# AdaLN block with linear attention and routed experts: per-group gate rows, a later table clear, per-batch norm-2 rows, one expert's weights per turn

## The diff under test

The rows of the first gate are broadcast in four transfers of four batches each into a tile of their own, and POOL multiplies them into Wo in four operations, the first where the single one stood, the others in turns 4, 5 and 6. The zeroing of the table (four DMAs issued by POOL) moves from ahead of the turns into turn 4. The shift and scale rows of the second norm are no longer broadcast for all 16 batches at the start, but one batch per turn, in step 5 of SP, into a ring of four slots. The expert weights are issued one expert (w1 and w2, two DMAs of 256 KB) per turn in the eight turns of the loop, instead of all in turn 6.

```diff
@@ -52,13 +52,15 @@
 LOADS = EARLY
 TRI = 3
 LAST_TURN = BATCHES + STEPS - 1
-LOAD_TURN = 6
 PLAN_TURN = EARLY_BATCHES + STEPS
 REST_TURN = LAST_TURN - 1
 WEIGHT_TURNS = (PLAN_TURN + 1, PLAN_TURN + 1, PLAN_TURN + 2)
 FETCH_TURN = PLAN_TURN + 1
 FETCHES = 4
 PLAN_PARTS = 7
+GROUP = 4
+GROUPS = BATCHES // GROUP
+ZERO_TURN = 4
 AHEAD = 2
 
 LN1_LO, LN2_LO, HEAD_LO, NRM = 0, T, 2 * T, 2 * T + T * HEADS
@@ -165,7 +167,8 @@
         gate_raw = sb("gate_raw", [BATCHES, 2, D])
         gate_abs = sb("gate_abs", [BATCHES, 2, D])
         mod_rows = sb("mod_rows_sb", [BATCHES, 4, D])
-        modB = sb("modB", [P, BATCHES, 3 * D])
+        gateB = sb("gateB", [P, BATCHES, D])
+        modB = sb("modB", [P, RING, 2 * D])
         wo_gate = sb("wo_gate", [P, BATCHES, D])
 
         x_sb = sb("x_sb", [P, BATCHES, T, D])
@@ -267,7 +270,9 @@
         gate_loaded, b1_loaded, b2_loaded = sem("gate_loaded"), sem("b1_loaded"), sem("b2_loaded")
         experts_loaded, b2_moved = sem("experts_loaded"), sem("b2_moved")
         x_loaded = [sem(f"x_loaded{b}") for b in X_FIRST]
-        mod_stored, gate_spread, mod_spread = sem("mod_stored"), sem("gate_spread"), sem("mod_spread")
+        mod_stored = sem("mod_stored")
+        gate_spread = [sem(f"gate_spread{g}") for g in range(GROUPS)]
+        mod_spread = [sem(f"mod_spread{s}") for s in range(RING)]
 
         consts = sem("consts")
         b2_step, b1T_ready, b1T_done = sem("b2_step"), sem("b1T_ready"), sem("b1T_done")
@@ -333,8 +338,9 @@
             sp.wait_ge(mod_done, 2)
             sp.dma_start(mod_dram, mod_rows[:, :, :].rearrange("b j d -> b (j d)")).then_inc(mod_stored, 16)
             sp.wait_ge(mod_stored, 16)
-            sp.dma_start(modB[:, :, 0:D], mod_dram[:, 0:D].partition_broadcast(P)).then_inc(gate_spread, 16)
-            sp.dma_start(modB[:, :, D:3 * D], mod_dram[:, D:3 * D].partition_broadcast(P)).then_inc(mod_spread, 16)
+            for g in range(GROUPS):
+                sp.dma_start(gateB[:, g * GROUP:(g + 1) * GROUP, :],
+                             mod_dram[g * GROUP:(g + 1) * GROUP, 0:D].partition_broadcast(P)).then_inc(gate_spread[g], 16)
             load_x(4)
 
             sp.wait_ge(b2_step, 6)
@@ -348,6 +354,9 @@
                     b, s = t.b(5), t.slot(5)
                     sp.wait_ge(x2_done, b + 1)
                     sp.dma_start(out_b[bass.ds(b, 1)].rearrange("o p t d -> p (o t) d"), x2_sb[:, s, :, :]).then_inc(x2_stored[s], 16)
+                    if not (isinstance(b, int) and b < RING):
+                        sp.wait_ge(h2_done, b - RING + 1)
+                    sp.dma_start(modB[:, s:s + 1, :], mod_dram[bass.ds(b, 1), D:3 * D].partition_broadcast(P)).then_inc(mod_spread[s], 16)
                 if t.live(6):
 
                     b, s = t.b(6), t.slot(6)
@@ -356,8 +365,8 @@
                     sp.dma_start(rows[:, s, :, ROW_G:ROW_G + D],
                                  mod_dram[bass.ds(b, 1), 3 * D:4 * D].partition_broadcast(P).to_broadcast([P, T, D])
                                  ).then_inc(gate_put[s], 16)
-                if at(t, LOAD_TURN):
-                    load_experts()
+                    if t.loop is not None:
+                        load_expert(t.b(8))
                 if at(t, FETCH_TURN):
                     for s in range(RING):
                         sp.wait_ge(scattered[s], 16 * (T * len(range(s, EARLY_BATCHES, RING)) + 1))
@@ -371,13 +380,11 @@
                 row = sp.value_load(first_i[0:1, bass.ds(j, 1)], min_val=0, max_val=EXPERTS * TOKENS - P)
                 sp.dma_start(got[:, s, :].bitcast(U32), table[bass.ds(row, P), :]).then_inc(fetched[s], 16)
 
-            def load_experts():
-
-                sp.dma_start(w1_sb[:, :].rearrange("p (e f) -> p e f", e=EXPERTS),
-                             w1.rearrange("e d f -> d e f")).then_inc(experts_loaded, 16)
-                for ch in range(CH):
-                    sp.dma_start(w2_sb[:, :].rearrange("p (e ch d) -> p e ch d", e=EXPERTS, ch=CH)[:, :, ch, :],
-                                 w2[:, ch * P:(ch + 1) * P, :].rearrange("e f d -> f e d")).then_inc(experts_loaded, 16)
+            def load_expert(e):
+
+                sp.dma_start(w1_sb[:, bass.ds(e * FF, FF)], w1[bass.ds(e, 1)].rearrange("o d f -> d (o f)")).then_inc(experts_loaded, 16)
+                sp.dma_start(w2_sb[:, bass.ds(e * FF, FF)].rearrange("p (ch d) -> p ch d", ch=CH),
+                             w2[bass.ds(e, 1)].rearrange("o (ch f) d -> f (o ch) d", ch=CH)).then_inc(experts_loaded, 16)
 
             turns(sp, turn)
 
@@ -447,15 +454,21 @@
             nc.gpsimd.tensor_copy(b2_part[:, 2, :], b2_rest[:, 1, :]).then_inc(b2_step, 1)
 
 
-            pool.wait_ge(zero_done, 1)
-            for s in range(RING):
-                pool.dma_start(table.rearrange("(e r) w -> r e w", e=EXPERTS)[0:P, s::RING, :],
-                               got[:, 0:1, :].bitcast(U32).to_broadcast([P, EXPERTS // RING, ROW])).then_inc(scattered[s], 16)
+            def clear_table():
+
+                pool.wait_ge(zero_done, 1)
+                for s in range(RING):
+                    pool.dma_start(table.rearrange("(e r) w -> r e w", e=EXPERTS)[0:P, s::RING, :],
+                                   got[:, 0:1, :].bitcast(U32).to_broadcast([P, EXPERTS // RING, ROW])).then_inc(scattered[s], 16)
+
+            def gate_weights(g):
+
+                pool.wait_ge(gate_spread[g], 16)
+                nc.gpsimd.tensor_tensor(wo_gate[:, g * GROUP:(g + 1) * GROUP, :], woT[:, :].unsqueeze(1).to_broadcast([P, GROUP, D]),
+                                        gateB[:, g * GROUP:(g + 1) * GROUP, :], ALU.mult).then_inc(wo_done, 1)
 
             pool.wait_ge(wT_done, 2)
-            pool.wait_ge(gate_spread, 16)
-            nc.gpsimd.tensor_tensor(wo_gate[:, :, :], woT[:, :].unsqueeze(1).to_broadcast([P, BATCHES, D]),
-                                    modB[:, :, 0:D], ALU.mult).then_inc(wo_done, 1)
+            gate_weights(0)
             pool.wait_ge(consts, N_CONST)
 
             def scatter(j, s):
@@ -475,25 +488,30 @@
                     nc.gpsimd.tensor_tensor(
                         gain[:, s % PAIR, :, :], silu_u[:, s % PAIR, :, :].rearrange("p t (h k) -> p (t h) k", k=HD),
                         inv[:, t.slot(0), HEAD_LO:NRM].unsqueeze(2).to_broadcast([P, T * HEADS, HD]), ALU.mult).then_inc(gain_done, 1)
+                if at(t, ZERO_TURN):
+                    clear_table()
+                for g in range(1, GROUPS):
+                    if at(t, ZERO_TURN + g - 1):
+                        gate_weights(g)
                 if t.live(7):
 
                     b, s = t.b(7), t.slot(7)
                     if isinstance(b, int) and b == 0:
-                        pool.wait_ge(mod_spread, 16)
                         for slot in range(RING):
                             pool.wait_ge(scattered[slot], 16)
+                    pool.wait_ge(mod_spread[s], 16 * (t.lap(7) + 1))
                     pool.wait_ge(xn2_done, 2 * b + 2)
                     if not (isinstance(b, int) and b == 0):
                         pool.wait_ge(h2_done, b)
                     nc.gpsimd.tensor_tensor(h2_part[:, :, :], xn2[:, s % PAIR, :, :],
-                                            modB[:, bass.ds(b, 1), 2 * D:3 * D].to_broadcast([P, T, D]), ALU.mult).then_inc(h2_step, 1)
+                                            modB[:, s:s + 1, D:2 * D].to_broadcast([P, T, D]), ALU.mult).then_inc(h2_step, 1)
                     if not (isinstance(b, int) and b < RING):
                         pool.wait_ge(scattered[s], 16 * (T * t.lap(7) + 1))
                     nc.gpsimd.tensor_copy(rows[:, s, :, ROW_TOK:ROW_TOK + 1].rearrange("p t o -> p (t o)"),
                                           token_no[:, bass.ds(b, 1), :].rearrange("p o t -> p (o t)"))
                     pool.wait_ge(h2_step, b + 2)
                     nc.gpsimd.tensor_tensor(rows[:, s, :, ROW_H:ROW_H + D], h2_part[:, :, :],
-                                            modB[:, bass.ds(b, 1), D:2 * D].to_broadcast([P, T, D]), ALU.add).then_inc(h2_done, 1)
+                                            modB[:, s:s + 1, 0:D].to_broadcast([P, T, D]), ALU.add).then_inc(h2_done, 1)
                 if t.live(8):
 
                     b, s = t.b(8), t.slot(8)
@@ -549,7 +567,7 @@
             def first_weights(j):
 
                 sc.wait_ge(plan_done, 1)
-                sc.wait_ge(experts_loaded, 16 * (1 + CH))
+                sc.wait_ge(experts_loaded, 16 * 2 * EXPERTS)
                 e = sc.value_load(expert_i[0:1, j:j + 1], min_val=0, max_val=EXPERTS - 1)
                 nc.scalar.activation(w1_tile[:, j, :], w1_sb[:, bass.ds(e * FF, FF)], ACT.Copy).then_inc(w1_first_done, 1)
 
@@ -1055,6 +1073,8 @@
                         pe.wait_ge(wo_done, 1)
                     else:
                         pe.wait_ge(x2_done, b)
+                    if isinstance(b, int) and b == 2:
+                        pe.wait_ge(wo_done, GROUPS)
```

(2 more changed lines are left out.)

## The program it belongs to

```python
mod = (silu(c) @ wmod).reshape(16, 6, 1, 128)
sa, ca, ga, sb, cb, gb = ...                  # shift, scale, gate, twice; one row of 128 per batch
ga = (2 * (ga >= 0) - 1) * maximum(abs(ga), 0.25)     # gb the same
h = layernorm(x) * (1 + ca) + sa              # x: 16 batches x 256 tokens x 128, float32
x = x + ga * attn(h)                          # linear attention, 16 heads of 8:
    # q, k = relu(proj)/scale, v, u = silu(proj); out = q @ (k^T v); srms_norm(out) * u; @ Wo^T
h = layernorm(x) * (1 + cb) + sb
e = argmax(h @ gate_w); p = softmax(h @ gate_w)[e]    # top-1 of 8 experts
x = x + gb * p * (gelu(h @ w1[e] + b1[e]) @ w2[e] + b2[e])   # w1: 128x512, w2: 512x128
```

## The kernel as it stood

| what | value |
|---|---|
| median of 3 runs | 232.18 us (230.25 to 234.64) |
| the profiled execution: its own time | 231.62 us |
| its span in the trace | 229.8 us |
| mean granted TensorE clock | 0.906 |
| PE, DVE, ACT, POOL busy | 80%, 61%, 60%, 63% |
| DMA moved | 27.24 MB, mean 119 GB/s |

### Its profile

How to read it: one execution, slowest core, us unless ns; L and a number is a source line. 1 busy time by engine, 2 the same in 40 slices (tenths; PEclk the granted TensorE clock), 3 DMA queues, 4 the chain that set the end, 5 groups by cost and what they waited for, 6 DMA issues and landing times.

```text
span 229.8 us, 6167 instructions
## 1 busy us (share of the span) xinstructions
PE 183.7 (80%) x1279; PEld 155.6 (68%) x1280; DVE 140.5 (61%) x812; ACT 138.8 (60%) x445; POOL 144.0 (63%) x169
## 2 busy tenths in 40 slices
PE   1888249999849999998765499799999999999910
PEld 1445146677646777777554398799999999999800
DVE  1777046889949999989999743465344434444300
ACT  2345415888857888998635554465666665666600
POOL 7260441148378778787785866576887777788850
PEclk9999958999999999999955559799999999999965
DMA  5469990199942343453564763326676555533200
GB/s 176 138 173 140 277 330 29 41 365 298 194 153 81 94 91 91 93 96 98 91 98 99 208 170 110 34 28 118 128 129 123 95 96 95 77 34 26 24 1 0
DMA packets 32408, 27.24 MB, mean 119 GB/s; under 512 B 3768, under 2 KB 29936, under 8 KB 32384
## 3 DMA queue, kind: packets, MB, share of 16 engines
q1 hardware_dynamic: 24624, 19.45, 35.9%
q0 software_dynamic: 7472, 7.39, 16.8%
q10 hardware_dynamic: 288, 0.13, 0.2%
HBM read 17.44 MB, written 9.97 MB: 119 GB/s over the span
## 4 chain that ended last, share of the span: by engine, by line
PE 47%; DVE 14%; DMA 11%; issue 9%; SPq 7%; POOL 5%; ACT 4%; another core or an unknown queue 1%; DVEq 0%; POOLq 0%; ACTq 0%
PE ps L1021 16%; PE ps L1032 14%; SPq L379 5%; DMA modB<-mod_rows 5%; DMA rows<-mod_rows 3%; PE ps L1069 2%; PE ps L1008 2%; PE ps L1049 2%; POOL wo_gate L457 2%; DMA wmod_sb<-in_L_wmod_dram 2%; PE ps L1061 2%; POOL out_dram L465 2%; PE ps L1058 2%; ACT xn L563 1%; DVE shift L842 1%
## 5 line engine op out<-in xcount | busy, mean ns | idle before, releaser
L465 POOL DMA_INDIRECT out_dram<-res,dst_no x39 | 61.0, 1564 | 19.5 <-issue 14.4
L545 ACT ACTIVATE actT<-ps,b1T 128x128 f32<-128x128 f32 x156 | 44.8, 368 | 26.8 <-PE ps L1021 26.0
L1021 PE MATMUL ps<-tT,w_tile 128*128 128x128 f32 x312 | 43.9, 287 | 1.4 <-issue 1.3
L1032 PE MATMUL ps<-w_sb,actT 128*128 x312 | 43.3, 283 | 0.5 <-issue 0.5
L504 POOL DMA_INDIRECT row_table<-rows,row_no x32 | 32.1, 1003 | 18.3 <-issue 5.4
L1021 PEld LDWEIGHTS ps<-tT,w_tile 128*128 128x128 f32 x312 | 40.4, 203 | 2.0 <-issue 1.8
L1032 PEld LDWEIGHTS ps<-w_sb,actT 128*128 128x128 f32 x312 | 39.3, 198 | 0.9 <-issue 0.7
L917 DVE COPY w_tile<-w_sb 128x512 f32 x36 | 15.4, 428 | 16.5 <-issue 14.4
L475 POOL TENSOR_TENSOR gain<-silu_u,inv 128x256 f32<-128x256 f32 x16 | 10.1, 628 | 22.8 <-DVE inv L728 22.4
L925 DVE TENSOR_TENSOR dst_no<-got,skip 128x1 uint32<-128x1 f32 x39 | 6.2, 159 | 29.0 <-PE ps L1034 24.7
L1111 PE MATMUL ps<-ident,gated 128*128 128x128 f32 x32 | 7.4, 315 | 15.0 <-DVE gated L854 14.6
(11 more groups left out here) (179 smaller groups left out, 439.7 us busy)
## 6 DMA issues: line engine op xcount, KB each, us to landing
got<-row_table SPq DMA_DIRECT2D x39, 129.0 KB, 2.5
modB<-mod_rows SPq DMA_DIRECT2D x1, 2048.0 KB, 17.8
out_dram<-x_sb SPq DMA_DIRECT2D x16, 128.0 KB, 2.0
rows<-mod_rows SPq DMA_DIRECT2D x16, 128.0 KB
w_sb<-in_L_ffn_w_dram SPq DMA_DIRECT2D x1, 2048.0 KB
w_sb<-in_L_ffn_w_dram SPq DMA_DIRECT2D x4, 512.0 KB
row_table<-got POOLq DMA_DIRECT2D x4, 258.0 KB
modB<-mod_rows SPq DMA_DIRECT2D x1, 1024.0 KB, 12.2
```

Source lines behind the costliest of these rows:

```text
L465: nc.gpsimd.indirect_dma_start(out=out_rows, out_offset=bass.IndirectOffsetOnAxis(ap=dst_no[:, s:s + 1], axis=0), in_=res[:, s, :], in_off ...
L545: last = nc.scalar.activation(actT[:, s, ch * P:(ch + 1) * P], hid_ps[:, k % PAIR, ch * P:(ch + 1) * P], ACT.Gelu, bias=b1T[:, bass.ds(e * ...
L1021: last = nc.tensor.matmul(hid_ps[:, k % PAIR, ch * P:(ch + 1) * P], w1_tile[:, s, ch * P:(ch + 1) * P], tT[:, s, :], start=True, stop=True)
L1032: nc.tensor.matmul(y, actT[:, s, ch * P:(ch + 1) * P], w2_sb[:, bass.ds(e * FF + ch * D, D)], start=(ch == 0), stop=False)
```

## Timing with the edit

The kernel now needs 2.8% less time.

The changed kernel takes 225.45 us (median of 10 runs, 223.55 to 226.22) against 231.57 us for the kernel before beside it: a ratio of 0.9723, with a 95% interval of 0.9674 to 0.9771. The profiled execution took 224.78 us with a span of 222.9 us (before: 231.62 and 229.8).

A forecast was written before the change was run, and what follows sets the result against it. The prediction took VectorE to hold the turns between two waits, with TensorE-bound expert tiles untouched. It summed 8.2 + 4 - 1 - 0.5 = 10.7 us off 232.2, so about 221.5 us, range 217 to 226.5.

The forecast's parts named there:

- the first mechanism: Ahead of turn 4: GpSimd no longer sits idle until all sixteen gate rows are spread; 8.2 us saved.
- The wait ahead of turn 4 goes, 8.2 us: Ahead of turn 4: first gate group multiplied by 20 us, VectorE then ends last at 22.68 instead of GpSimd at 30.92.
- About 1 us comes back in turn 4: Turn 4: table clear, one gate group and gain take GpSimd 4.9 us against a 5.36 us turn; at most about 1 us lost.
- The wait of turn 9 for the second gate's row goes, about 4 us: Turn 9: the scatter's 5.02 us wait for a row issued behind 4 MB of weights falls to usual idle under a microsecond.
- VectorE holds the turns, and the change leaves its work alone: Between the two waits: VectorE, busy 54.45 of 58 us in the steady stretch, holds the turns; its work is unchanged.
- 0.5 us for DMA traffic: Eight turns: spread weights and norm rows add about 0.64 MB per turn, with little wait, 0.5 us lost in all.
- The way to the other side: Turns 8 to 15: DMA saturates, rows come 1.5 us or more late, 12 us or more lost, 234 us; chance of slower 0.04.

The follow-up runs named there:

- The kernel with the burst: The changed kernel, but with the expert weights issued in turn 6 in five DMAs as before: 225.95 us, ratio 0.9713.

## Looking back

### Why the prediction held, and which of its terms were off

The kernel got faster by 6.1 us (231.57 to 225.45, ratio 0.9723 with an interval of 0.9674 to 0.9771) because GpSimd no longer waits for all sixteen gate rows ahead of turn 4, whose start came 7.99 us earlier. With the gate rows alone put into four groups, and everything else as before, the kernel took 225.27 us at a ratio of 0.9697 (0.9634 to 0.9760), which the runs don't tell from the whole change. In the traces this part is 5.41 of the 6.68 us that the change leads by at turn 19. The forecast was 221.5 us with a range of 217 to 226.5. The direction and the first mechanism held, and the size was 10.7 us forecast against 6.1. The time is inside the range because the range was wide: of the terms only the first had the right size.

- **The wait ahead of turn 4 goes, 8.2 us: held.** Turn 4's gain started at 30.89 us before and at 22.90 us after, 7.99 us. VectorE's inverse norms end last there, as forecast: GpSimd waited 3.54 us for them. The group was expected near 18 us and multiplied by 20 us; it was multiplied from 18.09 to 19.36 us.
- **About 1 us comes back in turn 4, for the table clear and a gate group that moved there: too small, and for the wrong reason.** It was 1.9 us (turn 4 took 6.05 us instead of 4.14), and 1.55 us up to turn 8. The step counted GpSimd's time against a turn of 5.36 us, as if only GpSimd had to fit; that length was read from turn 10, which follows the wait of turn 9, and not from turn 4. GpSimd did fit, with 0.98 us idle to spare. What grew was VectorE: an operation of the norms took 1.17 us instead of 0.18 beside a group's multiplication, and gated, its product of the attention's output with gain, took 1.47 and 1.48 us instead of 0.41 in turns 5 and 6. Without the three later multiplications turn 4 to turn 8 took 19.58 us instead of 22.31, and the kernel 221.40 us. So they cost about 2.7 us: 1.65 us in turn 4 and 0.54 us in each of turns 5 and 6. The clear has a part in it: with the clear left ahead of the turns, turn 4 took 5.15 us instead of 6.05. The Trainium skill (SBUF — State Buffer, section "SBUF: two separate sides") calls the port pair that VectorE and GpSimd share an exclusive lock, which a VectorE operation with two SBUF inputs needs against a GpSimd operation that reads SBUF, and whose loser waits for the whole instruction. The trace agrees: gated, 0.41 us alone, began 0.07 us behind a multiplication of 1.26 us, took 1.47, and ended 0.28 us after it.
- **The wait of turn 9 for the second gate's row goes, about 4 us: mis-sized.** It did go. Turns 9 and 10 together took 14.92 us in the kernel before (wait 5.02 us) and 14.13 us in a second profile of it (wait 4.03 us), against 12.27 us after: 2.7 or 1.9 us. And in the changed kernel with the weights back in turn 6, GpSimd waited 3.44 us, which lengthened that turn by 1.75 us, and the next turn was 0.6 us shorter, so 1.1 us is the price of that wait. The step set a wait of GpSimd against GpSimd's usual idle time of under a microsecond. The time ran on VectorE: in the changed kernel turn 9 to 10 takes 6.33 us with no such wait. The kernel with the burst took 225.95 us (ratio 0.9713), which the runs don't tell from 0.9723.
- **VectorE holds the turns, and the change leaves its work alone: the work stayed, its time did not.** VectorE does the same operations, but was busy 149.0 us after, against 140.5 us before and 145.2 us in the second profile of the kernel before. Its product and GpSimd's add into the row buffer start 0.04 us apart in the kernel before. In the first profile the product mostly went ahead (0.41 and 1.03 us), in the second mostly the add (0.97 and 0.72), and turns 10 to 15 took 33.49 and 35.74 us. After the change they took 35.93 us. So the 2.4 us that the two first profiles show as given back need not be a cost of the change: one and the same program shows 2.25 of them. Whether the change makes the long form more frequent is open. The product took its short 0.41 us in six of the eight loop turns in one profile of the kernel before and in one of eight in the other. With the gate rows in groups it did so in no profile, unless the add was held back.
- **0.5 us for DMA traffic: no cost seen.** Turns 11 to 15 took 29.99 us with the weights spread (DMA share 0.72 in that stretch) and 29.95 us with them loaded earlier (0.40).
- **The way to the other side, DMA saturation in turns 8 to 15, did not come.** VectorE was busy 44.41 of 46 us there at a DMA share of 0.73, and GpSimd waited for no transfer.

What stays open: what makes a turn of 6.05 us in the loop rather than 5.6 isn't the place of the add alone. With the add forced behind the product, gated fell to 0.41 us, but the norms' first operation rose from 0.15 to 0.52 us and the turn stayed at 6.07. That operation ended 0.03 us behind the add, and 1.32 us after gated's start, against 1.02 us in the kernel before with the product ahead and 1.41 us in the changed kernel. So most of what gated gave was lost to the add's later end. An order in which the add follows at once, as when it was already queued, wasn't tried. Moving the table clear wasn't tried by itself: one VectorE operation took 1.15 us beside it in the changed kernel, and none was stretched with the later gate groups left out. The part behind turn 19 took between 110.7 and 113.1 us in the profiles, longest where the granted clock from 115 to 150 us was lowest (0.61), so spans of single profiles don't rank kernels that lie within about 2 us.

### What to carry to other kernels

Cut a broadcast so that its first user waits only for its own part; here that was most of the gain. But an operation moved into GpSimd's idle time isn't free when VectorE sets the turn: price it by the VectorE operations that read SBUF beside it (here each of three grew by about 1 us, and the turns by 0.54 us in two cases and 1.65 us in the one that also held the table clear), not by whether GpSimd has room. Price a removed wait by what the turn's limiting engine gets back, and take the length of a steady turn from more than one execution before building a sum on it.

### What the runs showed of the hardware

- GpSimd's add and VectorE's product, both with two inputs in SBUF, held each other up, and with starts 0.04 us apart either went ahead, though the add's record starts first: 0.41 (product) and 1.03 us (add) in one execution, 0.97 and 0.72 us in another, of one program. In the four of turns 11 to 15 in which the order differed this made 2.0 us. Where the add started 0.12 to 0.14 us ahead, it went first in every loop turn of the changed kernel (product 0.87 or 0.88 us, add 0.72 or 0.73).
- Holding GpSimd back with a semaphore moved the collision here rather than removing it: the add started 0.15 us after gated's end and stretched the next small operation from 0.15 to 0.52 us.
- SP was held by issuing the large transfers: the four w2 transfers of 512 KB took 11.79 us to issue in turn 6. Spread as eight of 256 KB, one per turn, they took 0.40 to 0.50 us each. The w1 transfers beside them took 0.35 us, but for one of 1.31.
